# One routed-expert and spectral kernel: VectorE adds the linear part from PSUM, ScalarE takes half of the second group norm, the mixing products change order, and the projection is copied out in two halves

## The chip, the cores and the metric

The kernel runs on 1 core of one Trainium2 chip. The metric is the device time of one execution in microseconds, less is better. Five engines work side by side and meet at semaphores: TensorE (PE; its weight loads are PEld in the profile), VectorE (DVE), ScalarE (ACT), GpSimd (POOL) and SyncE (SP), which starts most transfers. Every engine carries out its own instructions in the order of the program.

## What is computed

The input `x` is 4 x 96 x 32 x 32 float32. Two layers follow each other, each behind a group norm (32 groups of 3 channels) and each added to its input:

1. Layer 0 sends every pixel to 2 of 8 experts (softmax of a 1x1 projection, top 2). An expert is a layer norm over the channels, a 1x1 convolution to 384, a 3x3 depthwise convolution, gelu, and a 1x1 convolution back to 96.
2. Layer 1 is spectral:

```
x1 = conv1x1(gn, 24 channels);  x_0, x_05, x_1 = its three groups of 8
Fre = frft2d(x_05, 0.5);  mag, pha = |Fre|, angle(Fre)
mag_out = W_mag (mask1 * conv3x3(mag * mask1) + mask2 * (W_f (mag * mask2)))   # with biases
pha_out = W_pha pha + b
ifrft = |frft2d(mag_out * exp(i pha_out), -0.5)|
fre = rfft2(x_1);  mo, po = W |fre| + b, W angle(fre) + b
x_1o = irfft2(mo * exp(i po));  x_0o = W_0 x_0 + b_0
out = x + conv2_w [x_0o, ifrft, x_1o]
```

The part of the output that comes from `x_0` is linear in the normed input: conv2, conv_0 and conv1 fold into one 96 x 96 matrix (`fold2`) and a bias (`bias2`). It is called the linear part below.

## The kernel before, in words

**Up to 490 us.** The first group norm, the routing and the folding of the expert weights take the first fifth. Then 71 tiles of 128 routed pixels run through gather, turn, hidden layer and projection (TensorE line 848 is the common matmul helper). Nothing of this is touched by the change.

**The second layer, from about 474 us.** Channels lie on 96 partitions, and the 4096 pixels along the free dimension in the order column, image, row. The residual x1 lies partly in `hood` (the first 3072 pixels) and partly in `tail`; `residual(at, n)` (L285) picks. The function `group_norm(1, ...)` of VectorE (L1190) takes statistics (L1195, L1199), passes twice through a small matmul and once through GpSimd for the power -1/2 (`root`, L518), then writes the normed `gn` with 16 instructions at L1222: four quarters of 8 columns, four images each; each quarter raises `gn_ready`.

TensorE projects `gn` column by column into PSUM (L1069 to L1073): 32 products of 128 moving columns, which fill all eight banks. One ScalarE copy (L771) brings the 16 spectral channels to `u`. Two transforms follow (L1077, L1083) with ScalarE copies between (L777 to L784), and give `re` and `im`. VectorE makes the angle of 128 x 512 values out of them with 14 instructions (L1461 to L1475), while GpSimd squares (L628 to L631) and ScalarE takes root and arctangent (L791, L793). Behind them TensorE runs the convolution (L1108), then `pmix` (phase mixing, bank 5), `rmix` (mixing of the rfft part, bank 6) and `mmix` (magnitude mixing, bank 7). VectorE adds the phase bias (L1488), waits until ScalarE has copied `rmix` (L800, L801), reduces all angles to one turn (L1491 to L1496) and raises `angle_ready`; ScalarE takes sine and cosine (L807, L809) and copies the amplitudes (L812); VectorE multiplies (L1500, L1501) and raises `yc_ready`. TensorE transforms back (L1140, L1149), and after squares and roots `mix` is turned and projected in eight groups (L1158 to L1177), added to the residual at L1512 and stored.

**The linear part.** `linear(g)` on TensorE (L1093) multiplies `fold2` by 512 columns of `gn`, eight times, into the banks of `LIN_BANK`: groups 0 to 3 behind the second transform, 4 and 5 behind `mmix`, 6 and 7 once `angle_ready` is up. ScalarE copies each group to `lin` with the bias (L788), between its other work. GpSimd adds `lin` to the residual (L644) and raises `lin_added`, which VectorE awaits in the last loop (L1511). The banks are written again behind `lin_copied`: bank 3 for group 5 (L1095), the banks of the back transform (L1137, L1147).

Of the kernel before, what the change touches and what calls it, by code (L numbers as in the profile page):

```python
# [14 lines left out]
P = B * H  # L15
# [8 lines left out]
GL = 4  # L24
# [126 lines left out]
def program(nc, x, gain, ln_b, w1, dw, bdw, w2, b2, wg, bg, conv1, conv1_t, conv0_t, conv0_b, conv2_t,  # L151
# [6 lines left out]
    with ctx:  # L158
# [10 lines left out]
        def sem(name):  # L169
            return ctx.enter_context(nc.semaphore(name))  # L170

        def part(region, at, shape, parts=128):

            v = region[0:parts, at:at + int(np.prod(shape))]
            if len(shape) == 2:
                v = v.rearrange("p (a b) -> p a b", b=shape[1])
            elif len(shape) == 3:
                v = v.rearrange("p (a b c) -> p a b c", b=shape[1], c=shape[2])
            return v
# [105 lines left out]
        def residual(at, n):  # L285
            if at < X_EARLY:
                return x_early[:, at:at + n]
            return x_late[:, at - X_EARLY:at - X_EARLY + n]
# [4 lines left out]
        lin = part(tail, y_at, [TOK], C)  # L293
# [24 lines left out]
        def more(shape, parts=128):  # L318
            used[0] += int(np.prod(shape))
            return part(tail_rest, used[0] - int(np.prod(shape)), shape, parts)  # L320
# [15 lines left out]
        bias2 = more([1], C)  # L336

# [38 lines left out]
        lin_ready, lin_copied, lin_added = sem("lin_ready"), sem("lin_copied"), sem("lin_added")  # L376
# [29 lines left out]
        def columns(t):  # L406

            return t.rearrange("c (w p) -> c w p", p=P)
# [7 lines left out]
        BANDS_EARLY = 2  # L416
        HOT_POOL = 3
# [81 lines left out]
        def _(pool):  # L499
# [141 lines left out]
            for g in range(NG):  # L641
                pool.wait_ge(lin_copied, g + 1)
                at = slice(g * 512, (g + 1) * 512)
                pool.tensor_tensor(residual(g * 512, 512), residual(g * 512, 512), lin[:, at], ALU.add).then_inc(lin_added, 1)  # L644


        @block.scalar
        def _(act):
# [110 lines left out]
            for g in range(NG):  # L759
                act.wait_ge(ld[f"y{g * YL // NG}"], 16 * TOP)  # L760
                for w in range(g * GW, (g + 1) * GW):
# [8 lines left out]
            act.wait_ge(u_ready, 1)  # L770
            act.activation(u.rearrange("p c w -> p w c"), ps[:, :, :].rearrange("p n (w c) -> p (n w) c", c=128)[:, :, 0:2 * CH],  # L771
                           ACT.Copy).then_inc(u_copied, 1)
# [13 lines left out]
            def linear(g):  # L786
                act.wait_ge(lin_ready, g + 1)
                act.activation(lin[:, g * 512:(g + 1) * 512], ps[0:C, LIN_BANK[g], :], ACT.Identity, bias=bias2[:, 0:1]).then_inc(lin_copied, 1)  # L788

# [4 lines left out]
            for g in range(4):  # L794
                linear(g)
# [7 lines left out]
            for g in range(4, 6):  # L803
                linear(g)
# [10 lines left out]
            for g in range(6, NG):  # L815
                linear(g)
# [29 lines left out]
        def _(pe):  # L846
# [222 lines left out]
            for w in range(W):  # L1069
                if w % (W // GL) == 0:  # L1070
                    pe.wait_ge(gn_ready, GL + w * GL // W + 1)
                last = mm(ps[:, w // 4, w % 4 * 128:(w % 4 + 1) * 128], columns(gn)[:, w, :], c1_sb[:, CH:])
            last.then_inc(u_ready, 1)  # L1073

            pe.wait_ge(ld["spectral"], 16)
            pe.wait_ge(u_copied, 1)
# [16 lines left out]
            def linear(g):  # L1093
                if g == 5:
                    pe.wait_ge(lin_copied, 3)  # L1095
                mm(ps[0:C, LIN_BANK[g], :], fold2, gn[:, g * 512:(g + 1) * 512]).then_inc(lin_ready, 1)
# [21 lines left out]
            for o in range(FCH):  # L1118
                for k in range(FCH):
                    last = mm(ps[:, 5, o * P:(o + 1) * P], mix_chunk(2, k, o), mp[:, k, 1, :], k == 0, k == FCH - 1)  # L1120
            last.then_inc(pmix_ready, 1)
            for o in range(FCH):
                for k in range(FCH):
                    last = mm(ps[:, 6, o * 2 * P:(o + 1) * 2 * P], mix_chunk(3, k, o),
                              mp[:, FCH + k, :, :].rearrange("p s r -> p (s r)"), k == 0, k == FCH - 1)
            last.then_inc(rmix_ready, 1)
            pe.wait_ge(comb_ready, 1)
# [4 lines left out]
            for g in range(4, 6):  # L1132
                linear(g)
            pe.wait_ge(angle_ready, 1)
            for g in range(6, NG):
                linear(g)
            pe.wait_ge(lin_copied, 4)  # L1137
# [9 lines left out]
            pe.wait_ge(lin_copied, NG)  # L1147
# [33 lines left out]
        def _(dve):  # L1181
# [8 lines left out]
            def group_norm(n, src, dst, arrived):  # L1190
# [27 lines left out]
                dve.wait_ge(rstd_out, n + 1)  # L1218
                for q in range(GL):
                    at = slice(q * W // GL, (q + 1) * W // GL)  # L1220
                    for b in range(B):
                        last = dve.tensor_scalar(columns(dst)[:, at, b * H:(b + 1) * H],  # L1222
                                                 columns(src(q * TOK // GL, TOK // GL))[:, :, b * H:(b + 1) * H],
                                                 gmean[:, n, b:b + 1], grstd[:, n, b:b + 1], ALU.subtract, ALU.mult)
                    last.then_inc(gn_ready, 1)
# [263 lines left out]
            step(last)  # L1489
            dve.wait_ge(rmix_copied, 1)  # L1490
# [10 lines left out]
            dve.tensor_tensor(yc[:, :, 1, :], amp, sin_t, ALU.mult).then_inc(yc_ready, 1)  # L1501
            dve.wait_ge(s2_ready, 1)
# [57 lines left out]
```

## Time and profile before

| | us |
|---|---|
| Median of 3 runs | 575.84 |
| Lowest and highest of them | 575.12, 581.09 |
| The profiled execution | 577.94 |
| Its span, first to last instruction | 576.0 |
| PE, DVE, ACT, POOL busy | 470.9, 406.0, 197.6, 232.0 |

The span is what the rows of the trace add up to; the execution that was profiled took 1.94 us more than its span and 2.1 us more than the median of the three runs. The stretch before 490 us and the last 86 us have different limits, so the busy shares of the whole span say little on the change. Rows carry the line of the source, the engine, the operation, and `out<-in`.

### The profile page before, as it was taken

To read this page: it belongs to the slowest core of one execution; us is meant where nothing else is said; L and a number is where in the kernel's file an instruction comes from. 1 tells how busy PE (TensorE), PEld (TensorE's weight loads), DVE (VectorE), ACT (ScalarE), POOL (GpSimd) and SP (SyncE) were. 2 spreads that over 40 slices of the span, in tenths; PEclk is the share of its full clock that TensorE was granted. 3 is DMA by queue.
4 is the path that set the end of the run, shared out by engine and by line. 5 is a ranking of instruction groups with operands and counts; after the bars stand their busy time and mean duration, and the time that the engine had idled before them with its cause. 6 is when DMAs were issued, how large, how long until landed. Compare 5 with 4: busy or idle time off the path is not lost.

```text
span 576.0 us, 10033 instructions
## 1 busy us (share of the span) xinstructions
PE 470.9 (82%) x2704; PEld 423.7 (74%) x2705; DVE 406.0 (70%) x675; ACT 197.6 (34%) x475; POOL 232.0 (40%) x259
## 2 busy tenths in 40 slices
PE   0667767259999999999999999999999945297574
PEld 0666656159999999999999999999999933285442
DVE  4798899757777777777777777777777617838634
ACT  0145674313333333333333233323333206024254
POOL 0414735223444443443344334434443259925330
PEclk9997886769999999999999999999999986587779
DMA  8507700467777666555655666666665435000003
GB/s 220 171 0 165 167 2 2 118 168 215 207 205 207 200 194 203 199 198 194 200 199 199 199 199 199 199 199 199 200 198 170 120 121 215 1 1 0 0 1 110
DMA packets 58256, 85.89 MB, mean 149 GB/s; under 512 B 8388, under 2 KB 49476, under 8 KB 58006
## 3 DMA queue, kind: packets, MB, share of 16 engines
q1 hardware_dynamic: 49540, 50.29, 29.3%
q0 software_dynamic: 7952, 35.23, 20.0%
q8 instruction: 13, 0.21, 0.2%
q10 hardware_dynamic: 738, 0.05, 0.1%
q14 instruction: 13, 0.11, 0.1%
HBM read 42.84 MB, written 10.13 MB: 92 GB/s over the span
## 4 chain that ended last, share of the span: by engine, by line
PE 68%; DVE 20%; DMA 4%; issue 2%; POOL 2%; ACT 2%; SPq 1%; DVEq 0%; POOLq 0%
PE ps L848 62%; PE ps L975 4%; DVE arena L1320 3%; DMA k_early<-in_const 2%; DVE hood L1241 2%; DVE arena L1222 1%; DVE tile_e L1337 1%; DMA hood<-hood 1%; PE ps L910 1%; DVE stats L1195 1%; DVE arena L1327 1%; DVE tvar L1254 1%; PE ps L1162 1%; DMA hood<-hoods,src_idx 1%; DVE tail L1494 1%
## 5 line engine op out<-in xcount | busy, mean ns | idle before, releaser
L848 PE MATMUL ps<-wt_parts,hood_parts 128*128 x852 | 186.7, 355 | 15.6 <-DVE hood_parts L1423 15.6
L848 PEld LDWEIGHTS ps<-wt_parts,hood_parts 128*128 128x128 f32 x852 | 144.7, 191 | 16.7 <-issue 16.1
L571 POOL DMA_INDIRECT mixed<-loop_sb,dst_idx x71 | 70.1, 987 | 176.2 <-DVE loop_sb L1413 172.2
L1407 DVE STREAM_TRANSPOSE ps<-hood 128x896 f32<-128x896 f32 x71 | 130.5, 1838 | 13.7 <-DMA hood<-hood 8.6
L732 ACT ACTIVATE loop_sb<-ps 128x384 f32<-128x384 f32 x71 | 34.9, 491 | 223.6 <-PE ps L848 223.6
L1417 DVE COPY loop_sb<-ps 128x384 f32<-128x384 f32 x71 | 39.6, 558 | 67.5 <-PE ps L975 67.3
L848 PE MATMUL ps<-wt_high,hood_parts 128*128 x284 | 73.3, 339 | 0.0
L848 PEld LDWEIGHTS ps<-w_sb,loop_sb 128*128 128x128 f32 x426 | 58.5, 191 | 19.6 <-issue 1.0
L566 POOL DMA_INDIRECT hood<-hoods,src_idx x48 | 47.7, 994 | 35.7 <-DMA hood<-hood 16.6
L848 PE MATMUL ps<-w_sb,loop_sb 128*128 x426 | 57.2, 270 | 0.7 <-DVE loop_sb L1417 0.7
L848 PE MATMUL ps<-wt_whole,loop_sb 128*128 x142 | 57.3, 484 | 0.0
L848 PEld LDWEIGHTS ps<-wt_high,hood_parts 128*128 128x128 f32 x284 | 52.0, 189 | 0.0
L736 ACT ACTIVATE hood_parts<-ps 128x512 fp32r<-128x512 f32 x71 | 42.6, 599 | 21.8 <-DVE ps L1407 20.3
L1420 DVE TENSOR_TENSOR hood_parts<-ps,hood_parts 128x512 fp32r<-128x512 f32 x71 | 48.3, 681 | 1.6 <-ACT hood_parts L736 1.5
L848 PE MATMUL ps<-whole_parts,hood_parts 128*128 x142 | 48.0, 338 | 0.0
L975 PE MATMUL ps<-k_sb,loop_sb 128*128 128x128 f32 x213 | 34.9, 273 | 0.0
L910 PE MATMUL ps<-k_sb,hood 128*128 128x128 f32 x126 | 25.2, 331 | 11.7 <-DVE hood L1241 5.5
L1413 DVE TENSOR_TENSOR loop_sb<-ps,b_sb 128x96 f32<-128x96 f32 x71 | 18.1, 255 | 23.2 <-PE ps L848 22.9
L910 PEld LDWEIGHTS ps<-k_sb,hood 128*128 128x128 f32 x126 | 20.9, 213 | 15.2 <-DVE hood L1241 6.6
L848 PE MATMUL ps<-tail,tail_rest 128*128 128x256 f32 (+3 forms) x72 | 23.2, 481 | 9.8 <-DVE tail L1475 4.8
L566 POOL DMA_INDIRECT loop_sb<-hoods,src_idx x23 | 22.3, 970 | 17.9 <-DMA hood<-loop_sb 12.1
L1423 DVE TENSOR_TENSOR hood_parts<-ps,hood_parts 128x256 fp32r<-128x256 f32 x71 | 29.4, 414 | 0.0
(241 smaller groups left out, 653.8 us busy)
## 6 DMA issues: line engine op xcount, KB each, us to landing
hood<-hood SPq DMA_DIRECT2D x192, 112.0 KB
hood<-loop_sb SPq DMA_DIRECT2D x92, 112.0 KB
hoods<-turn SPq DMA_DIRECT2D x4, 1164.0 KB, 17.0
tail<-mixed SPq DMA_DIRECT2D x8, 384.0 KB, 6.1
arena<-in_x SPq DMA_DIRECT2D x4, 384.0 KB, 6.9
w_sb<-in_w SPq DMA_DIRECT2D x1, 1152.0 KB, 15.0
hood<-in_x SPq DMA_DIRECT2D x1, 1152.0 KB, 7.0
out<-hood SPq DMA_DIRECT2D x6, 192.0 KB, 2.1
```

The lines of the kernel that those rows point to most:

```text
L566: pool.indirect_dma_start(rows_sb[t % SLOT][:, 0:ROW], None, hoods[:, :], bass.IndirectOffsetOnAxis(ap=src_idx[:, t:t + 1], axis=0)).then_ ...
L571: pool.indirect_dma_start(mixed[:, :], bass.IndirectOffsetOnAxis(ap=dst_idx[:, t:t + 1], axis=0), res[:, t % RING, :], None).then_inc(scat ...
L732: act.activation(hid, ps[:, 4 + s % 2, 0:INNER], ACT.Gelu).then_inc(gelu_ready, 1)
L736: act.activation(hood_r[:, s % 2, 0:KA, :], first_bank, ACT.Copy).then_inc(hood_high, 1)
L848: return pe.matmul(o, lhsT, rhs, start=first, stop=last, **more)
L910: last = pe.matmul(ps[:, a, (k % KA) * 128:(k % KA + 1) * 128], v[:, k, :], ident, start=k % KA == 0, stop=k % KA == KA - 1 or k == KC - 1 ...
L975: last = pe.transpose(ps[:, 6, j * 128:(j + 1) * 128], hid[:, j * 128:(j + 1) * 128], ident)
L1407: dve.transpose(turned.rearrange("p (k i t) -> p t k i", k=KC, t=QUART), quarters_sb[s % TURN].rearrange("p (t j k) -> p t k j", t=QUART, ...
L1413: dve.tensor_tensor(res[:, (s - 3) % RING, :], ps[:, 7, 0:C], b2_sb[:, bass.ds(e, 1), :].rearrange("p a c -> p (a c)"), ALU.add).then_inc( ...
L1417: dve.tensor_copy(hid_t, ps[:, 6, 0:INNER]).then_inc(hid_copied, 1)
L1420: dve.tensor_tensor(hood_r[:, s % 2, KS:KS + KA, :], turned[:, 0:KA * 128].rearrange("p (k i) -> p k i", i=128), hood_r[:, s % 2, 0:KA, :] ...
L1423: dve.tensor_tensor(hood_r[:, s % 2, KS + KA:2 * KS, :], turned[:, KA * 128:KS * 128].rearrange("p (k i) -> p k i", i=128), hood_r[:, s % ...
```

## The change

VectorE takes over what ScalarE and GpSimd did for the linear part: one instruction per group reads the bank, adds bias and residual and writes the residual. Four groups are added right behind the phase bias (`LIN_EARLY`), four behind `yc_ready`. `lin` and `lin_copied` are gone; who waited for `lin_copied` now waits for `lin_added`. TensorE does `rmix` before `pmix`, and group 5 of the linear part now follows `angle_ready`. In the second group norm VectorE computes `tail_shift` = -mean * rstd, and ScalarE norms images 2 and 3 of each quarter with it, VectorE images 0 and 1. `u` is copied in two halves, the first while TensorE fills the other four banks.

```diff
+        tail_shift = more([B], C)
+        LIN_EARLY = 4
@@ gpsimd
-            for g in range(NG):
-                pool.wait_ge(lin_copied, g + 1)
-                at = slice(g * 512, (g + 1) * 512)
-                pool.tensor_tensor(residual(g * 512, 512), residual(g * 512, 512), lin[:, at], ALU.add).then_inc(lin_added, 1)
@@ scalar
-            act.wait_ge(u_ready, 1)
-            act.activation(u.rearrange("p c w -> p w c"), ps[:, :, :].rearrange("p n (w c) -> p (n w) c", c=128)[:, :, 0:2 * CH],
-                           ACT.Copy).then_inc(u_copied, 1)
+            act.wait_ge(shift_ready, 1)
+            for q in range(GL):
+                at = slice(q * W // GL, (q + 1) * W // GL)
+                for b in range(B // 2, B):
+                    last = act.activation(columns(gn)[:, at, b * H:(b + 1) * H],
+                                          columns(residual(q * TOK // GL, TOK // GL))[:, :, b * H:(b + 1) * H],
+                                          ACT.Identity, scale=grstd[:, 1, b:b + 1], bias=tail_shift[:, b:b + 1])
+                last.then_inc(gn_shared, 1)
+            for h in range(2):
+                at = slice(h * W // 2, (h + 1) * W // 2)
+                act.wait_ge(u_ready, h + 1)
+                act.activation(u[:, :, at].rearrange("p c w -> p w c"),
+                               ps[:, 4 * h:4 * h + 4, :].rearrange("p n (w c) -> p (n w) c", c=128)[:, :, 0:2 * CH],
+                               ACT.Copy).then_inc(u_copied, 1)
...
-            def linear(g):
-                act.wait_ge(lin_ready, g + 1)
-                act.activation(lin[:, g * 512:(g + 1) * 512], ps[0:C, LIN_BANK[g], :], ACT.Identity, bias=bias2[:, 0:1]).then_inc(lin_copied, 1)
...
-            for g in range(4):
-                linear(g)
...
-            for g in range(4, 6):
-                linear(g)
...
-            for g in range(6, NG):
-                linear(g)
@@ tensor
                     pe.wait_ge(gn_ready, GL + w * GL // W + 1)
+                    pe.wait_ge(gn_shared, w * GL // W + 1)
...
-            last.then_inc(u_ready, 1)
+                if at == W // 2 - 1:
+                    last.then_inc(u_ready, 1)
...
-            pe.wait_ge(u_copied, 1)
+            pe.wait_ge(u_copied, 2)
...
                 if g == 5:
-                    pe.wait_ge(lin_copied, 3)
+                    pe.wait_ge(lin_added, 3)
...
 -            for o in range(FCH):
-                for k in range(FCH):
-                    last = mm(ps[:, 5, o * P:(o + 1) * P], mix_chunk(2, k, o), mp[:, k, 1, :], k == 0, k == FCH - 1)
-            last.then_inc(pmix_ready, 1)
...
             last.then_inc(rmix_ready, 1)
+            for o in range(FCH):
+                for k in range(FCH):
+                    last = mm(ps[:, 5, o * P:(o + 1) * P], mix_chunk(2, k, o), mp[:, k, 1, :], k == 0, k == FCH - 1)
+            last.then_inc(pmix_ready, 1)
...
-            for g in range(4, 6):
-                linear(g)
+            linear(4)
             pe.wait_ge(angle_ready, 1)
+            linear(5)
             for g in range(6, NG):
                 linear(g)
-            pe.wait_ge(lin_copied, 4)
+            pe.wait_ge(lin_added, 4)
...
-            pe.wait_ge(lin_copied, NG)
+            pe.wait_ge(lin_added, NG)
@@ vector
+                if n == 1:
+                    dve.scalar_tensor_tensor(tail_shift, gmean[:, 1, :], -1.0, grstd[:, 1, :], ALU.mult, ALU.mult).then_inc(shift_ready, 1)
...
-                    for b in range(B):
+                    for b in range(B if n == 0 else B // 2):
...
             step(last)
+            def linear(g):
+                dve.wait_ge(lin_ready, g + 1)
+                dve.scalar_tensor_tensor(column_group(g), ps[0:C, LIN_BANK[g], :], bias2[:, 0:1], column_group(g),
+                                         ALU.add, ALU.add).then_inc(lin_added, 1)
+            dve.wait_ge(small_copied, 2)
+            for g in range(LIN_EARLY):
+                linear(g)
             dve.wait_ge(rmix_copied, 1)
...
             dve.tensor_tensor(yc[:, :, 1, :], amp, sin_t, ALU.mult).then_inc(yc_ready, 1)
+            for g in range(LIN_EARLY, NG):
+                linear(g)
```

## Rows read from the trace of the kernel before

**Rows 1.** Stretches: length, busy PE, PEld, DVE, ACT, POOL, then clock, DMA, GB/s.
```profile
0.00:490.00 490.00, 417.88 (x2476) 384.41 (x2477) 356.19 (x597) 169.73 (x425) 197.32 (x221) 0.94 0.57 172
490.00:576.00 86.00, 52.98 (x228) 39.31 (x228) 49.85 (x79) 27.88 (x50) 34.70 (x39) 0.77 0.06 19
```
**Rows 2.** Chain that ended last, in order of time: start us, us, what.
```profile
498.58 2.95 DVE tail L1222 x4
...
501.67 10.72 PE ps L848 x64
...
512.42 1.04 ACT tail L771
...
538.34 5.05 PE ps L848 x16
...
544.66 0.44 DVE tail L1491
...
550.18 8.55 PE ps L848 x20
```
**Rows 3.** Timeline, VectorE and GpSimd in the angle: start us, us, engine, line, operation.
```profile
530.65 6.35 POOL L644 TENSOR_TENSOR hood<-hood,tail 96x512 f32<-96x512 f32 x4 [3.56 <-ACT tail L788]
530.90 1.64 DVE L1471 SCALAR_TENSOR_TENSOR tail<-tail 128x512 f32<-128x512 f32 x1
537.59 0.69 DVE L1475 SCALAR_TENSOR_TENSOR tail<-tail 128x512 f32<-128x512 f32 x1
```
**Rows 4.** The same view, range reduction and what lies beside it.
```profile
545.58 4.03 DVE L1494 SCALAR_TENSOR_TENSOR tail<-tail 128x512 f32<-128x512 f32 x3
545.92 3.14 POOL L644 TENSOR_TENSOR hood<-hood,tail 96x512 f32<-96x512 f32 x2 [8.92 <-ACT tail L788]
```
**Rows 5.** Instructions of L1222, L1512 and L1488: count, ns min/median/max or busy us, mean ns.
```profile
L1222 DVE TENSOR_SCALAR tail<-hood,gmean,grstd x12: 692/702/1146, 498.6 to 506.2; 96x256 f32<-96x256 f32 x12
L1512 DVE TENSOR_TENSOR hood<-hood,ps x6: 678/683/684, 566.9 to 571.4; 96x512 f32<-96x512 f32 x6
L1488 DVE TENSOR_SCALAR tail<-ps,tail_rest 128x128 f32<-128x128 f32 x2 | 0.6, 347 | 0.7 <-PE ps L848 0.7
```
**Rows 6.** Timeline: small VectorE operations, ScalarE copies, products of the linear part.
```profile
495.75 0.16 DVE L1213 TENSOR_TENSOR gdev<-mv,gmean 96x4 f32<-96x4 f32 x1
495.94 0.49 DVE L1214 TENSOR_TENSOR gvar<-gdev 96x4 f32<-96x4 f32 x1
514.73 0.60 ACT L777 ACTIVATE tail<-ps 128x512 f32<-128x512 f32 x1 [1.28 <-PE ps L848]
515.22 0.38 ACT L778 ACTIVATE tail<-ps 128x256 f32<-128x256 f32 x1
520.12 3.67 PE L848 MATMUL ps<-tail,tail_rest 96*96 96x512 f32 x8 [0.75 <-ACT tail L784]
```
**Rows 7.** TensorE in chosen stretches: stretch, length, busy (instructions), granted clock, DMA.
```profile
512.40:513.60 1.20, 0.01 (x1) 1.00 0.00 0
525.90:527.10 1.20, 0.00 (x0) 0.50 0.00 0
533.60:535.90 2.30, 0.00 (x0) 1.00 0.00 0
536.00:538.30 2.30, 0.00 (x0) 0.50 0.00 0
```
**Rows 8.** The same view: pieces of four busy stretches at either clock.
```profile
501.67:508.67 7.00, 7.00 (x33) 0.50 0.00 0
508.67:512.39 3.72, 3.71 (x33) 1.00 0.00 0
538.34:542.75 4.41, 4.41 (x14) 0.50 0.00 0
550.18:553.62 3.44, 3.44 (x4) 0.50 0.00 0
```

**Rows 9.** Timeline, VectorE's next work behind `yc_ready`.
```profile
561.44 0.42 DVE L1503 TENSOR_TENSOR tail<-tail 128x256 f32<-128x256 f32 x1 [7.93 <-ACT tail L830]
```

More of the change, by code:

```diff
@@ L292, in program @@
         y_sb = part(tail, y_at, [TOP, W, C])
-        lin = part(tail, y_at, [TOK], C)
         mp = part(tail, y_at + TOK, [NCH, 2, P])
@@ L375, in program @@
         c2b_high, mix_high, mix_low = sem("c2b_high"), sem("mix_high"), sem("mix_low")
-        lin_ready, lin_copied, lin_added = sem("lin_ready"), sem("lin_copied"), sem("lin_added")
+        lin_ready, lin_added = sem("lin_ready"), sem("lin_added")
+        shift_ready, gn_shared = sem("shift_ready"), sem("gn_shared")
         squared, c1_padded = sem("squared"), sem("c1_padded")
@@ L1071, in _ @@
                     pe.wait_ge(gn_ready, GL + w * GL // W + 1)
+                    pe.wait_ge(gn_shared, w * GL // W + 1)
+                half_no, at = divmod(w, W // 2)
                 last = mm(ps[:, w // 4, w % 4 * 128:(w % 4 + 1) * 128], columns(gn)[:, w, :], c1_sb[:, CH:])
-            last.then_inc(u_ready, 1)
+                if at == W // 2 - 1:
+                    last.then_inc(u_ready, 1)
             pe.wait_ge(ld["spectral"], 16)
-            pe.wait_ge(u_copied, 1)
+            pe.wait_ge(u_copied, 2)
             for k in range(NCH):
@@ L1119, in _ @@
                 for k in range(FCH):
-                    last = mm(ps[:, 5, o * P:(o + 1) * P], mix_chunk(2, k, o), mp[:, k, 1, :], k == 0, k == FCH - 1)
-            last.then_inc(pmix_ready, 1)
-            for o in range(FCH):
-                for k in range(FCH):
                     last = mm(ps[:, 6, o * 2 * P:(o + 1) * 2 * P], mix_chunk(3, k, o),
```

## The prediction, made before the changed kernel ran

> **What bounds the kernel now.** I first cut the span at 490 us with the busy times by stretch [rows 1]. Before the cut TensorE is busy 418 of 490 us; the change touches nothing there. In the last 86 us no engine is busy for more than 53 us and the mean granted clock is 0.77: one chain passes between the engines. So I read the chain of waits in order of time [rows 2], where an edit pays only if it stands there: VectorE norms the first quarter (2.95 us), TensorE projects (10.72), ScalarE copies `u` (1.04), VectorE makes the angle up to 538.3, TensorE mixes (5.05), VectorE reduces the angles from 544.66, TensorE transforms back from 550.18. The linear part, which the change rebuilds, is not on it: ScalarE's copies and GpSimd's additions run beside.
>
> They cost all the same, and the timeline of VectorE and GpSimd shows where [rows 3, 4]. An operation on 128x512 with two SBUF inputs takes 0.69 us where GpSimd is idle (L1475), and 1.64 us beside GpSimd's additions (L1471). L1471 to L1474 are four such operations of 1.63 or 1.64 us, all but the end of the last inside GpSimd's four additions of 530.65 to 537.00. The three of L1494 sum to 4.03 us: the first starts before GpSimd does and takes 0.70, the other two 1.65 each.
>
> **The change, part by part.** Signs: minus is time won on the chain.
>
> *Start of the projection.* The first quarter takes 2.95 us now: four instructions, one of 1146 ns, the rest near 700 [rows 2, 5]. VectorE keeps two and gets the small shift instruction in front. Nearest to that are L1213 and L1214, also 96x4 with two SBUF inputs: 0.16 and 0.49 us [rows 6]. At best 0.17 + 0.70 + 0.65 = 1.5 us, at worst 0.65 + 1.15 + 0.65 = 2.45 us. ScalarE's two, by L778 (0.38 us each, [rows 6]), are done sooner. I take 0.5 + 0.70 + 0.65 = 1.85: **-1.1**, bounds -0.5 and -1.45. The other quarters come every 1.4 us or so while TensorE needs 1.9 to 3.4 for one, so from then on it waits for nothing, as now. The Trainium skill, SBUF — State Buffer, section "Who interferes with whom", speaks against this term: a VectorE instruction with two SBUF inputs waits for the whole of a GpSimd instruction that reads SBUF, and GpSimd is busy there. By that rule the shift instruction would tend to the upper bound, and the sum would be 0.6 us smaller.
>
> *Copy of `u`.* Half of it moves beside TensorE's second half. 512 elements cost 1.03 us; what halving the size gives is seen at L777 and L778, 0.60 against 0.38 us [rows 6]. The remaining half costs about 0.6: **-0.4**, bounds -0.2 and -0.5.
>
> *The angle.* GpSimd is idle from its mask products to the end. Four operations fall from a pitch of 1.66 to 0.72: **-3.8**. No other wait takes the place: L1471 follows its forerunner with no wait for the arctangent now, and TensorE has finished the convolution that L1479 reads by 533.6 [rows 7], while L1475 would end at 534.5. ScalarE is idle there, with or without L788.
>
> *The mixing products.* They take 5.05 us [rows 2], of which 4.41 at clock 0.50 [rows 8], as TensorE has stood still from 533.6 to 538.3 and its clock, still at 1.00 up to 535.9, has gone down to 0.50 [rows 7]. With the angle 3.8 us earlier it stands still for 1 us. Over the gap of 1.2 us at 512.4 the clock stayed at 1.00 [rows 7]. At the full clock a product of 128 columns goes by 0.12 us a record (31 records in 3.72 us, [rows 8]) and one of 256 by about twice that: 8 x 0.24 + 8 x 0.12 + 0.1 = 2.95: **-2.1**; bounds 0 (clock low again) and -2.2.
>
> *From the mixing to the range reduction.* Now `pmix` goes first, so the 1.27 us from 543.39 to 544.66 are ScalarE's four copies of `rmix`. In the new order these lie beside `pmix`, but VectorE now has on the path the two of L1488 (0.61 us, [rows 5]), with 0.05 between, and four additions. By L1512 one of 96x512 with an input in PSUM takes 0.68 us, and 0.60 from start to start in a row: 0.68 + 3 x 0.60 = 2.5. Together 3.2 - 1.27 = **+1.9**, the one real price of the change: VectorE goes through them in order, ahead of its wait for `rmix`, with all four products long ready. Bounds: +1.6, and +6 if each took the 1.65 us of L1471, which I exclude from the sum, as GpSimd is idle by then.
>
> *Range reduction.* Two of L1494 fall from 1.65 to 0.71: **-1.9** [rows 4].
>
> *Linear products behind the angle.* Three instead of two stand between `angle_ready` and the back transform. Now the two take 3.44 us at clock 0.50 [rows 8], and the chain runs on without a break from them to the back transform (8.55 us, 20 instructions, [rows 2]): what VectorE needs to raise `yc_ready` is already covered in full. The third costs 0.87 us at the full clock (3.67 us for eight records, two a product, [rows 6]) and 1.72 at the low one. As the time spent at the low clock is the same, it is work at the full clock that is added at the end: **+0.9**, bounds 0 and +1.7. Group 5 waits for `lin_added` 3, raised long before `angle_ready`.
>
> *At no cost.* Groups 4 to 7 of the additions (2.5 us) lie behind `yc_ready`, where VectorE now stands idle for 7.93 us until L1503 [rows 9]; if that cover failed they would hold the bank-3 product at most 1 us. The awaits of `lin_added` come no later than those of `lin_copied` did relative to that. No DMA and no SP instruction is added or moved.
>
> **Sum**: -1.1 - 0.4 - 3.8 - 2.1 + 1.9 - 1.9 + 0.9 = -6.5 us. The profiled execution took 577.94, which gives 571.4; it lies 2.1 above the median of the runs, so against 575.84 I expect 569.4, or 1.1% less. About 1% (5.8 us) is what a measurement of this kernel can tell from no change.
>
> **Rivals.**
> (1) *The clock does not follow the work.* TensorE's clock rose 7.0 us after its first product at 501.67, but 4.4 us after that at 538.34 [rows 8]. If it rises at a fixed moment, 1.1 us earlier at the start buys only 1.1 x (1 - 0.12 / 0.21) = 0.5, and if it falls in spite of the short gap, the mixing saves nothing: -6.5 + 0.6 + 2.1 = -3.8, 572.0 us. For it: the linear products end at 523.8 [rows 6] and by 525.9 the clock is at 0.50 [rows 7], after some 2 us. Against: it held over 1.2 us [rows 7]. The Trainium skill, TensorE: Matmul & The Clock Gate, section "What's actually happening", says that activity is judged on a time base that runs freely and does not restart with the work; the unequal rises here agree with it. Chance 0.2.
> (2) *The additions on VectorE cost more than the relief gives* (the other side). Its place is between L1488 and L1491, its price 1.9 us at 0.6 us an addition. If the slow operations of the angle are slow for another reason than GpSimd, 3.8 + 1.9 + 2.1 fall away and -1.5 + 1.9 + 0.9 = +1.3 remains: 577.1 us. With each addition at 1.65 us as well it is +5.5 to +6, 581.5. It decides for slower as soon as the relief of the two stretches is under 1.3 us of the expected 5.7. Against it speak six operations, each slow exactly while GpSimd runs, and L1475, 0.69 at once when it has ended. Chance 0.11, a third of it at the dear end.
> (3) *The stages win what I say, but the 490 us ahead move by as much as a few us either way*, as the three runs do among themselves (575.12 to 581.09): 566 to 574 us. Chance 0.12.
> The forecast itself has 0.57.
>
> **Chances and range.** The forecast lies barely beyond 1% (570.1): of its 0.57 some 0.42 is faster by over 1%, with 0.03 of rival 1 and 0.04 of rival 3. Faster 0.49, within 1% 0.46 (the rest of these, and most of rival 2), slower by over 1% 0.05. The bounds of the terms add up to -8.4 (567.4) and, with the mixing at the low clock, -1.4 (574.4); not all fall on one side. I give 566.8 to 573.8.
>
> **What would show it.** In the timeline after: no GpSimd instruction behind L638; L1471 to L1474 at 0.69 us, L1494 three times 0.70; the first products of `rmix` at clock 1.00 with some 3 us from first to last product of the mixing; four additions of 0.6 to 0.68 us just ahead of the range reduction; the projection starting about 1 us sooner after `grstd`; about 0.9 us more from `angle_ready` to the last product of the first back transform. It is wrong if L1471 stays above 1 us with GpSimd idle, if the additions take over 1 us each, or if the mixing still takes 5 us.

## The result

The changed kernel took 572.65 us (median of 12 runs, 570.26 to 576.77), the kernel before 577.0 (12 runs, 573.43 to 582.08). The ratio is 0.9942, with a 95% interval of 0.9917 to 0.9966: faster by 0.6%, or 3.4 us (2.0 to 4.8), where 6.5 us were forecast. The two medians lie further apart, 4.35 us; this text goes by the ratios and their intervals. Runs over 1.5% above the fastest of their kernel are left out of the ratios, as 580.56 us in the second comparison (11 runs of the changed kernel), which gave 0.9939 (0.9908 to 0.9970).

The profiled execution of the changed kernel happened to be the fastest of its twelve: 570.26 us, span 568.5, against a span of 576.0. Its chain of waits in order of time (start us, us, what), to be held against [rows 2]:

```profile
497.34 0.61 DVE tail_rest L1221
...
497.97 1.10 ACT tail L771 x2
...
499.21 10.09 PE ps L846 x64
...
509.32 0.61 ACT tail L778
...
531.02 2.90 PE ps L846 x16
...
534.59 2.72 DVE hood L1496 x4
...
537.67 0.44 DVE tail L1504
...
540.86 8.73 PE ps L846 x22
...
555.45 3.03 PE ps L1163 x16
```

The mixing takes 2.90 us instead of 5.05, and the four additions (L1496) now stand on the chain. The last row is one the prediction did not look at: the first turn of `mix` takes 3.03 us, where the same 16 products took 1.91 in the kernel before. The timeline of VectorE shows what became of the slow operations of [rows 3, 4]:

```profile
527.37 0.69 DVE L1474 SCALAR_TENSOR_TENSOR tail<-tail 128x512 f32<-128x512 f32 x1
528.82 0.69 DVE L1476 TENSOR_TENSOR tail<-tail 128x512 f32<-128x512 f32 x1
...
538.14 2.15 DVE L1506 SCALAR_TENSOR_TENSOR tail<-tail 128x512 f32<-128x512 f32 x3
```

All are at 0.69 us (0.72 from start to start) with GpSimd idle, and the three of the range reduction take 2.15 us instead of 4.03. Instructions by line (count, ns min/median/max, first and last start) show what the new work costs:

```profile
L1496 DVE SCALAR_TENSOR_TENSOR hood<-ps,tail_rest,hood x6: 737/738/747, 534.6 to 544.8; 96x512 f32<-96x512 f32 x6
L771 ACT ACTIVATE tail<-hood,tail_rest,grstd x6: 586/588/600, 498.0 to 500.4; 96x256 f32<-96x256 f32 x6
L1221 DVE SCALAR_TENSOR_TENSOR tail_rest<-gmean,grstd x1: 595/595/595, 497.3 to 497.3; 96x4 f32<-96x4 f32 x1
```

In this one execution the stretches that were edited come out near the sum. The span is 7.5 us shorter, but 1.2 us of that lie ahead of the power -1/2, where nothing was changed; from there on it is 6.3 us, in which 1.6 us lost in the last stretch are already counted. One execution was not the average, though. The table has the stretches of all profiles of the two kernels, each from the start of the instruction named to the start of the next (three of before: the one shown, and the runs p2_before and p4_before; four of after: the one shown, e1_again, p1_changed, p3_changed).

| Stretch, us | before | after | forecast of the difference | mean difference |
|---|---|---|---|---|
| power -1/2 done to projection | 3.12, 3.13, 3.12 | 1.90, 1.90, 1.90, 1.90 | -1.1 | -1.2 |
| to first transform | 11.92, 10.86, 10.59 | 10.85, 10.45, 10.08, 10.01 | -0.4 | -0.8 |
| to angle | 6.51, 6.51, 6.52 | 6.51, 6.51, 6.51, 6.52 | 0 | 0 |
| to mixing | 18.24, 18.22, 18.22 | 14.45, 14.45, 14.45, 14.45 | -3.8 | -3.8 |
| to range reduction | 6.32, 5.76, 5.61 | 6.21, 7.88, 7.89, 7.89 | -2.1 + 1.9 = -0.2 | **+1.6** |
| to TensorE behind `angle_ready` | 5.52, 5.52, 5.52 | 3.63, 3.62, 3.63, 3.63 | -1.9 | -1.9 |
| to the sum of squares | 11.26, 10.98, 10.90 | 11.44, 12.08, 11.88, 11.84 | +0.9 | +0.8 |
| to first turn of `mix` | 3.16, 3.16, 3.15 | 3.15, 3.16, 3.14, 3.15 | 0 | 0 |
| to the end of the last addition | 8.62, 8.59, 8.62 | 10.19, 12.16, 12.37, 12.40 | 0 | **+3.2** |

The stretches without a TensorE burst in them repeat to 0.02 us, those with one do not. Of these the two in bold miss their forecast, by 1.8 and 3.2 us. The mean differences add up to -2.1 us, so these seven profiles show somewhat less of a gain than the 3.4 us of the twelve runs, and somewhat too large a shortfall.

### The profile page after: what moved, and what is told of

The parts are those of the page before. It is cut to its first block, busy times and chain, and to the rows that moved or that the text cites. A ratio compares the mean times of both kernels' runs of the same rounds, so it can differ in the third digit from the quotient of the medians.

```text
span 568.5 us, 10032 instructions
## 1 busy us (share of the span) xinstructions
PE 470.1 (83%) x2704; PEld 421.3 (74%) x2705; DVE 401.8 (71%) x676; ACT 197.2 (35%) x476; POOL 219.8 (39%) x251
## 4 chain that ended last, share of the span: by engine, by line
PE 67%; DVE 20%; DMA 5%; issue 3%; ACT 2%; POOL 2%; SPq 1%; DVEq 0%; POOLq 0%
PE ps L846 61%; PE ps L973 4%; DVE arena L1323 3%; DMA k_early<-in_const 2%; DVE hood L1244 2%; DVE arena L1225 1%; DMA hood<-loop_sb 1%; DVE tile_e L1340 1%; DMA hood<-hood 1%; PE ps L1163 1%; DVE stats L1196 1%; PE ps L908 1%; DVE arena L1330 1%; DVE tvar L1257 1%; DMA hood<-hoods,src_idx 1%
## 5 line engine op out<-in xcount | busy, mean ns | idle before, releaser
L973 PEld LDWEIGHTS ps<-k_sb,loop_sb 128*128 128x128 f32 x213 | 27.4, 140 | 2.5
```

What stands on the lines that cost most here:

```text
L973: last = pe.transpose(ps[:, 6, j * 128:(j + 1) * 128], hid[:, j * 128:(j + 1) * 128], ident)
```

## The experiments

All ratios are against the kernel before on the same chip, with 95% intervals; 0.01 of a ratio is 5.8 us. "Unread products" are matmuls into a free bank whose result nobody reads.

### The changed kernel again, and more profiles of both kernels

**e1_again**, no edit.

> The changed kernel once more. Theory A (the steps cost what the chain of waits says, and executions differ by the moments at which TensorE's clock rises and falls): from the end of the power -1/2 to the end of the span it takes 68 to 73 us in this profile too, the difference to the first profile lies in stretches at clock 0.50, and the ratio to the kernel before is 0.990 to 0.995. Theory B (the shortfall against the forecast lies ahead of 490 us, in work that was not changed): the last stretch takes 71.2 us as in the first profile and what differs lies ahead of it.

Measured: 0.9939. In its profile the last stretch took 12.16 us and the mixing with what follows 7.88, at a clock that fell in either. The start of the statistics lay at 488.8 us against 487.8, so some of the spread is ahead of the second layer, but most of the 5 us between the two spans is in the table above: theory A.

**p1_changed** and **p3_changed**, no edit to the changed kernel; **p2_before** and **p4_before**, no edit to the kernel before. One profile each.

> The changed kernel, a further profile. Theory A2: from the first turn of mix to the last addition 10 to 13 us, at clock 0.50 for some part, as in its two profiles so far. Rival C (chance): 8.6 us.

> The kernel before, a further profile. Theory A2: 8.6 us from the first turn of mix to the last addition. Rival C: 10 us or more.

> The changed kernel again, for the count. Theory A2: 10 to 13 us in the last stretch. Rival C: 8.6 us.

> The kernel before again, for the count. Theory A2: 8.6 us in the last stretch. Rival C: 10 us or more.

Measured: 12.37 and 12.40 us in the last stretch of the changed kernel, 8.59 and 8.62 in that of the kernel before. TensorE in four stretches of p1_changed (stretch, length, busy, granted clock, DMA, GB/s):

```profile
528.50:529.50 1.00, 1.00 (x11) 1.00 0.00 0
529.60:531.40 1.80, 0.03 (x1) 1.00 0.00 0
531.50:535.00 3.50, 3.50 (x9) 0.54 0.00 0
558.04:570.41 12.37, 11.13 (x40) 0.54 0.29 86
```

The same view of p2_before, its last stretch:

```profile
562.65:571.24 8.59, 6.83 (x40) 1.00 0.40 124
```

In p1_changed the convolution ended at full clock at 529.6, TensorE stood still for 1.9 us, and the clock fell 0.3 us after the mixing had begun at 531.50. The last stretch begins in the same way. Microsecond by microsecond (stretch, length, busy, granted clock, DMA, GB/s) p1_changed reads there:

```profile
557.00:558.00 1.00, 0.00 (x0) 1.00 0.00 0
558.00:559.00 1.00, 0.96 (x9) 1.00 0.00 0
559.00:560.00 1.00, 1.00 (x7) 0.55 0.00 0
560.00:561.00 1.00, 1.00 (x4) 0.50 0.00 0
```

So the clock is still at 1.00 at the end of the pause and in the first products, and falls while TensorE is at work: in the four profiles of the changed kernel 0.5, 1.2, 1.1 and 1.1 us into the last stretch, and in the three with a slow mixing 0.7, 0.3 and 0.2 us into the mixing. In the last stretch the same 40 products keep TensorE busy for 11.13 us at clock 0.54 where they took 6.83 at 1.00. Piece by piece the chains of p1_changed and then of p2_before read:

```profile
531.50 4.58 PE ps L846 x16
...
536.75 2.72 DVE hood L1496 x4
...
558.04 2.60 PE ps L1163 x16
560.64 0.67 PE ps L846
561.31 0.98 PE ps L1163 x4
```

```profile
562.65 1.91 PE ps L1162 x16
564.55 0.39 PE ps L848
564.95 0.55 PE ps L1162 x4
```

A round of turn and projection is 1.65 us instead of 0.94. The chain of the last loop runs over TensorE at either clock, so every round carries that price.

### The two stretches held at full clock, one by one

**e8_last_warm**: in the changed kernel, ahead of the last turn.

```diff
+            def warm(bank, n, width=384):
+                for _ in range(n):
+                    mm(ps[:, bank, 0:width], ident, k_sb[:, 0:width])
...
+            warm(7, 3)
             pe.wait_ge(mix_high, 2)
```

> The changed kernel with three such products only, behind the last back transform and ahead of the last turn. Theory A: the stretch from the first turn of mix to the last addition takes 8.6 us in this profile, as in the kernel before, where the changed kernel took 10.2 and 12.2; 1.5 to 2 us less than the changed kernel, ratio to the kernel before 0.989 to 0.992. Rival (those two profiles were chance and the last stretch costs both kernels the same on average): under 0.7 us less.

Measured: 0.9895 (0.9869 to 0.9922), median 570.15: 0.0047 or 2.7 us less than the changed kernel. The last stretch, same view:

```profile
555.97:564.60 8.63, 6.86 (x40) 0.95 0.39 123
```

**e9_before_last_warm**: the same edit in the kernel before.

> The kernel before with three unread products ahead of the last turn and no other change. Theory A2 (the changed kernel loses to the clock in its last stretch what the kernel before mostly does not): under 1.3 us less than the kernel before, ratio 0.998 to 1.001, where the same products gained the changed kernel 0.5%. Rival C (both kernels lose alike there, so the last stretch does not explain the shortfall): 2.5 us less, ratio 0.994 to 0.997.

Measured: 0.9996 (0.9969 to 1.0023), with 8.59 us in the stretch. The kernel before had nothing to win there, and the changed kernel 2.7 us. That speaks against rival C, whose range of ratios ends where this interval begins.

**x1_mix_warm**: in the changed kernel, between convolution and mixing.

```diff
+            warm(5, 2)
             pe.wait_ge(pha_ready, 1)
```

> The changed kernel with two unread products between the convolution and the mixing, the last stretch as changed. Theory A2: from the first mixing product to the range reduction 6.2 us, as in the first profile of the changed kernel, not 7.9; 1 to 2 us less than the changed kernel, unless the last stretch moves too; ratio to the kernel before 0.990 to 0.993. Rival: the clock falls later instead and nothing is won, 0.994.

Measured: 0.9923 (0.9897 to 0.9948), 6.10 us from the first mixing product to the range reduction, where three of four profiles of the changed kernel have 7.9. The unread products ended a little late and held the mixing up by 0.2 us (14.67 us from the start of the angle, not 14.45), so 1.6 us are won in this profile. By the ratio it is about 1 us less than the changed kernel, and the intervals overlap: a gain is not shown by the times alone.

**x2_mix_last_warm**: both edits.

> The changed kernel with two unread products ahead of the mixing and three ahead of the last turn. Theory A2: the forecast's sum is reached, 6.5 us less than the kernel before or a little more, ratio 0.986 to 0.990, both stretches at 6.2 and 8.6 us in the profile. Rival (something else is missing too): 0.991 or more.

Measured: 0.9880 (0.9848 to 0.9912), median 568.45, with both stretches as expected. TensorE from the first mixing product to the end of group 4, and in the last stretch:

```profile
530.95:535.60 4.65, 4.64 (x26) 1.00 0.00 2
555.01:563.64 8.63, 6.86 (x40) 1.00 0.39 123
```

The two-by-two table in us against the kernel before: neither -3.4, mixing -4.4, last stretch -6.1, both -6.9. With both clocked terms as the forecast assumed them, the forecast 6.5 us are there. The interval of x2_mix_last_warm lies clear of the changed kernel's (0.9917 to 0.9966), so it is shown that the two stretches together hold the missing 3 us. How they share it is less sharp: 2.7 us for the last stretch with an interval that just touches that of the changed kernel, about 1 us for the mixing with one that overlaps it.

### What each part is worth

**e4_norm_only**: the kernel before with the shared group norm and the halved copy, the linear part as it was.

```diff
-                    for b in range(B):
+                    for b in range(B if n == 0 else B // 2):
...
-            act.wait_ge(u_ready, 1)
+            for h in range(2):
+                act.wait_ge(u_ready, h + 1)
```

> Only the group norm is shared and u copied in two halves, everything on the linear part is as before. Theory A: 1.5 us less than the kernel before, ratio 0.9974; in the trace the projection starts 1.2 us sooner behind the power -1/2 and the transform 0.4 us sooner behind the projection. Rival (a clock that does not follow gives back part of it): 0.5 us less, ratio 0.999.

Measured: 0.9947 (0.9929 to 0.9965), 3.1 us where 1.5 were expected. The projection starts 1.90 us behind the power, as foreseen; the rest of its profile (10.40 to the first transform, 8.61 at the end) lies within what the kernel before shows. The size of this result is above both theories and I can't say why. Of the forecast 6.5 us 1.5 were for this half of the edits and 5.0 for the other, so with what follows the shortfall lies all in the linear part and the mixing order.

**e3_linear_only**: the changed kernel with the norm and the copy as before.

```diff
-                    for b in range(B if n == 0 else B // 2):
+                    for b in range(B):
```

> Only the linear part and the mixing order are changed, the group norm is VectorE's alone and u is copied in one piece. Theory A: 1.5 us more than the changed kernel; the mixing products at clock 1.00 and L1474 to L1477 near 0.69 us as in the changed kernel; 0.993 to 0.997 of the kernel before. Rival (the two groups of edits help each other through the clock): 2.5 us or more above the changed kernel.

Measured: 0.9973 (0.9951 to 0.9995), 1.6 us, so 1.9 us above the changed kernel, at the edge between the two. VectorE's slow operations were at 0.69 us here, in e4_norm_only still at 1.63 (timeline of VectorE, e3_linear_only and then e4_norm_only):

```profile
530.34 0.69 DVE L1461 SCALAR_TENSOR_TENSOR tail<-tail 128x512 f32<-128x512 f32 x1
```

```profile
529.14 1.63 DVE L1489 SCALAR_TENSOR_TENSOR tail<-tail 128x512 f32<-128x512 f32 x1
```

e3_linear_only takes both GpSimd's additions and ScalarE's copies away. Which of the two slowed VectorE is seen in the kernel before (timeline, ScalarE):

```profile
529.91 2.39 ACT L788 ACTIVATE tail<-ps,tail_rest 96x512 f32<-96x512 f32 x4
```

The copies ended at 532.30, while VectorE stayed at 1.63 us an operation up to 537.55, as long as GpSimd was adding [rows 3]. So GpSimd is the cause of the slow operations. The linear part relieves VectorE of 5.7 us and brings 1.6 in the end: the additions, the third product and the clock take the rest back. In this kernel's one profile the last stretch was at 8.60 us, but the one from `angle_ready` to the sum of squares at 12.42.

**e2_order_back**: the changed kernel with `pmix` ahead of `rmix`, one block of three lines moved.

```diff
+                    last = mm(ps[:, 5, o * P:(o + 1) * P], mix_chunk(2, k, o), mp[:, k, 1, :], k == 0, k == FCH - 1)
+            last.then_inc(pmix_ready, 1)
...
             last.then_inc(rmix_ready, 1)
-                    last = mm(ps[:, 5, o * P:(o + 1) * P], mix_chunk(2, k, o), mp[:, k, 1, :], k == 0, k == FCH - 1)
-            last.then_inc(pmix_ready, 1)
```

> The changed kernel with pmix ahead of rmix again, the rest as changed. Theory A: VectorE then has the phase bias and its four additions (3.3 us) beside rmix (1.9 us) and ScalarE's four copies (1.2 us) instead of behind both products: from the first mixing product to the first range reduction 4.2 us instead of 6.3, so 2 us less than the changed kernel, 0.987 to 0.991 of the kernel before. Rival (the order of the two products makes no difference, as what counts is the sum of TensorE's work): the same as the changed kernel within 0.5 us. Rival of the change's own order (putting rmix first hides ScalarE's copies): 1.2 us more than the changed kernel.

Measured: 0.9890 (0.9846 to 0.9933), 2.8 us less than the changed kernel, median 568.93. Timeline:

```profile
532.84 0.61 DVE L1491 TENSOR_SCALAR tail<-ps,tail_rest 128x128 f32<-128x128 f32 x2 [0.44 <-PE ps L846]
533.49 2.72 DVE L1496 SCALAR_TENSOR_TENSOR hood<-ps,tail_rest,hood 96x512 f32<-96x512 f32 x4
535.56 0.37 ACT L802 ACTIVATE tail<-ps,tail_rest 128x128 f32<-128x128 f32 x1 [9.14 <-PE ps L846]
536.73 0.43 DVE L1503 TENSOR_SCALAR tail<-tail 128x512 f32<-128x512 f32 x1 [0.52 <-ACT tail L803]
```

The additions (533.49 to 536.21) lie beside `rmix` and ScalarE's copies, and VectorE even waits 0.52 us for ScalarE. The stretch takes 5.76 us although the mixing products took 4.57 in this profile; with them at 4.58 it took 7.89 in p1_changed. With the new order the additions stand behind everything; the swap that hides ScalarE's 1.15 us exposes VectorE's 3.3. With VectorE doing the additions the old order is the better one in the trace; in the times the two intervals overlap by a little (up to 0.9933 here, from 0.9917 in the changed kernel).

**e10_fifth_ahead**: the changed kernel with group 5 ahead of the wait.

```diff
-            pe.wait_ge(angle_ready, 1)
             linear(5)
+            pe.wait_ge(angle_ready, 1)
```

> The changed kernel with group 5 of the linear products ahead of the wait for angle_ready, so that two and not three stand between it and the back transform. Theory A2: the back transform ends 0.9 us sooner behind angle_ready, and as it then stands to the clock as before, the last stretch is at 1.00 more often: 1 to 3 us less than the changed kernel, ratio to the kernel before 0.989 to 0.993. Rival (only the work counts): 0.9 us less or nothing.

Measured: 0.9885 (0.9851 to 0.9918), median 570.1: 3.3 us less than the changed kernel, in the range of theory A2. The two intervals only just touch, so the gain may be anything from 0.9 to 5.7 us, and the rival, the 0.9 us of work alone, is not clearly excluded. The execution that was profiled was the slowest of its seven (576.3), and had the last stretch all at the low clock:

```profile
558.22:571.56 13.34, 12.11 (x40) 0.50 0.26 80
```

A gain is shown; that it comes from a last stretch more often at full clock is not, as the one profile shows the opposite.

### Unread products in all idle stretches

**e5_before_warm**: the kernel before with unread products in all of TensorE's idle stretches of the second layer.

```diff
+            for q in range(XL - 1):
+                pe.wait_ge(stat_done, q + 1)
+                warm(5, 1)
+                warm(5, 1, 192)
             group_norm(1)
+            warm(5, 4)
...
+            warm(7, 3)
             pe.wait_ge(kron_ready, 4 * FCH + 2)
...
+            warm(5, 5)
             pe.wait_ge(pha_ready, 1)
...
+            pe.wait_ge(lin_copied, 1)
+            warm(1, 4)
             pe.wait_ge(angle_ready, 1)
...
+            warm(7, 3)
             pe.wait_ge(mix_high, 2)
```

> The kernel before with products added that nobody reads, in TensorE's idle stretches of the second layer (beside the statistics, ahead of the projection, the convolution, the mixing and the last turn), so that its clock has no reason to fall. Theory A (executions differ by the clock in the last 80 us): the clock stays at 1.00 from the projection on, the projection takes 7.7 us instead of 10.7, the mixing 2.9 instead of 5.05, the back transform 7.2 instead of 8.6: 6 to 7 us less than the kernel before, ratio 0.988 to 0.990, and runs spread less than the 2.2 us (standard deviation) of the kernel before. Theory B (the spread and the shortfall are made ahead of 490 us): the stretches shorten alike, but the spread stays.

Measured: 0.9985 (0.9956 to 1.0014), a miss: nothing won, and the runs spread as before (standard deviation 2.1 us against 1.7 of the kernel before in the same comparison). So theory A's 6 to 7 us are out. TensorE in its profile:

```profile
526.50:533.50 7.00, 7.00 (x42) 1.00 0.00 0
533.60:536.40 2.80, 0.00 (x0) 1.00 0.00 0
537.58:543.50 5.92, 5.92 (x19) 0.50 0.00 0
```

The convolution went at full clock, was done earlier by that, and the five unread products behind it ended at 533.5, four microseconds before the mixing could begin: the mixing ran at 0.50. A stretch made faster where VectorE sets the end only lengthens the pause behind it. The products under the statistics delayed the mean besides (9.98 us from the first statistics to the power's end, 9.55 in the kernel before). The spread that did not shrink gives theory A's other half, that the clock of the second layer makes the executions of one kernel differ, no support; as the clock was not held throughout, it does not refute it either.

**e6_after_warm**: the changed kernel with such products, two instead of four ahead of the projection, none ahead of the mixing, five in bank 1 behind `lin_added` 1.

> The changed kernel with the same kind of products. Theory A: the clocked terms of the sum fall out (mixing -2.1, the third linear product +0.9), and -1.2 - 0.4 - 3.8 + 2.1 - 1.9 = -5.2 us against the kernel before with such products remains; about 566 us, ratio to the kernel before 0.979 to 0.983. Theory B: the distance to the kernel before with such products is that of the two plain kernels, 3.5 to 4.3 us.

Measured: 0.9831 (0.9794 to 0.9867), median 567.64, 9.8 us less than the kernel before. Against e5_before_warm it is 8.9 us, where theory A had 5.2 and theory B 3.5 to 4.3: neither held. In its profile the mixing was still slow (7.90 us to the range reduction), and the gain lay behind it: 13.52 us from the range reduction to the sum of squares, where the changed kernel takes 15.1 to 15.7, and 8.60 in the last stretch.

**e7_back_warm**: e6_after_warm with `pmix` first.

> The changed kernel with such products and with pmix ahead of rmix again. Theory A: from the first mixing product to the range reduction 4.5 us instead of 6.2, so 1.7 us less than the changed kernel with such products, ratio to the kernel before 0.976 to 0.980, the fastest so far. Rival (the gain of the old order was the clock's and is gone when it is held): no difference to the changed kernel with such products.

Measured: 0.9827 (0.9802 to 0.9852), median 566.71. The stretch behind the first mixing product is 5.77 us against 7.90 in the profile of e6_after_warm, but not the 4.5 us expected, as the clock fell 0.4 us into the mixing here too. The ratios are the same within their intervals: inconclusive on the order once the clock is held elsewhere.

### Faster than both

**e11_back_fifth_last**: e2_order_back, e10_fifth_ahead and e8_last_warm together.

> The changed kernel with pmix ahead of rmix, group 5 ahead of angle_ready, and three unread products ahead of the last turn. Theory A2: against the changed kernel -2 (order), -0.9 (group 5), -2 to -2.6 (last stretch): about 567.5 us, ratio to the kernel before 0.980 to 0.986. Rival (these gains are the same gain): not under 0.989, where each alone stands.

Measured: 0.9861 (0.9824 to 0.9898), median 568.7. Lower than each alone (0.9885 to 0.9895) by 1.4 to 2 us, but the interval reaches from theory A2's range to where each stands alone, so it does not tell whether the gains are partly the same gain.

**e12_all_ahead_warm**: e7_back_warm with groups 5 to 7 ahead of the angle.

```diff
             linear(4)
-            pe.wait_ge(lin_added, 1)
-            warm(1, 5)
-            pe.wait_ge(angle_ready, 1)
             linear(5)
+            pe.wait_ge(rmix_copied, 1)
             for g in range(6, NG):
                 linear(g)
+            warm(1, 5)
```

> The changed kernel with pmix ahead of rmix, groups 5 to 7 ahead of angle_ready, and unread products in all idle stretches of TensorE's second layer. Theory A2: behind angle_ready only the wait for yc_ready (3.4 us) and the back transform at clock 1.00 (3.9 us) remain, 7.3 us where the changed kernel took 8.7; ratio to the kernel before 0.977 to 0.981, the fastest. Rival: the idle stretch ahead of yc_ready lets the clock fall, 9 us or more there, and the same time as without moving the groups (0.983).

Measured: 0.9803 (0.9759 to 0.9847), median 566.78, the lowest run 562.63. In its chain the back transform stands behind `yc_ready` alone:

```profile
545.08 3.71 PE ps L847 x16
```

It is the fastest kernel here by the ratio, 2% below the kernel before and 1.4% below the changed one, though not clear of e7_back_warm, whose median is the same (566.71). Nor do the profiles show a gain from moving the groups: in e7_back_warm the three products behind `angle_ready` took 2.82 us at full clock and were done at 543.00, `yc_ready` came at 543.5, and the back transform started at 543.65, also for 3.71 us. From the range reduction to the sum of squares it is 13.53 us there and 13.54 here. At full clock these products are covered by the wait for `yc_ready`.

## Why the prediction was wrong, point by point

- **Start of the projection**, -1.1 forecast, -1.2 in every profile. That the sum came out is in part luck. The shift instruction took 0.595 us and not 0.5, and ended when GpSimd's instruction beside it did (497.30 + 0.62 against 497.34 + 0.59). By the Trainium skill, SBUF — State Buffer, section "Who interferes with whom", a VectorE instruction with two SBUF inputs contends with a GpSimd instruction that reads SBUF; the trace agrees. ScalarE's two took 0.59 us each and not the 0.38 of L778: they were not done sooner, as the prediction had it, but were the last that TensorE waited for.
- **Copy of `u`**, -0.4: the copy on the path takes 0.61 us instead of 1.04. Right. (The stretch it lies in has a mean of -0.8, as TensorE's projection is in it.)
- **The angle**, -3.8, and **the range reduction**, -1.9: right to 0.1 us in every profile. GpSimd's additions were what slowed VectorE.
- **The mixing products**, -2.1: the step that failed first. "With the angle 3.8 us earlier it stands still for 1 us" took the end of the convolution from one execution in which TensorE's clock had risen late in it, 5.3 us after its first product. In the first profile of the changed kernel it was so too, and the pause was 1.1 us. In the three others the clock rose 4.1 to 4.6 us after the first product, the convolution ended earlier, the pause was 1.9 us, and the clock fell 0.2 to 0.7 us into the mixing: products forecast at 2.95 us took 2.90 once and 4.6 three times. The base of the term was a single execution as well: 5.05 us before, but 4.48 and 4.34 in p2_before and p4_before. So the means differ by 0.5 us and not by 2.1. Rival 1 named the fall and had 0.2.
- **Four additions on the path**, +1.9: the stretch from the end of the mixing to the range reduction took 3.3 us where 3.2 were summed, with 2.72 and not 2.5 for the four additions (738 ns each, not 0.68). Right within 0.2 us. What I did not ask is whether the order of the products still served once these were there; with the old order they cost nothing (e2_order_back).
- **Third linear product**, +0.9: +0.8 on the mean, +0.2 in the profile shown. Right for a low clock; at full clock throughout (e7_back_warm) the three products are covered and cost nothing.
- **The last stretch**, no term at all, and no reason given: the step that failed most. The prediction's sum goes no further than the first back transform and so puts everything behind it at nothing. It was 8.6 us at full clock in the kernel before and became 11.8 on average, with no instruction of it changed. The pause of TensorE ahead of it is 3.3 us in both kernels. The clock then stays up in all three profiles of the kernel before, and falls 0.5 to 1.2 us into the stretch in all four of the changed one. e8_last_warm prices it at 2.7 us, and e9_before_last_warm shows that the kernel before had nothing to win there.
- **Rival 2** (the slower side) did not come: the additions cost 0.74 us and the relief was all there.
- **Rival 1**, 572.0 us or -3.8, lies near what was measured, for another sum. Its mixing term came in three of four profiles; its weak gain at the start did not (-1.2 and -0.8 on the mean in the first two stretches), and the last stretch, the larger loss, is not in it. In the same way 572.65 us lies in the given range of 566.8 to 573.8 although no bound in it stands for the last stretch.
- **The bounds** do not add up as given: the lower ones make -8.25 and not -8.4, and with the mixing at the low clock, the additions at their +1.9 and the others at their upper bounds it is -2.8 (573.0) and not -1.4 (574.4).
- **What a measurement can tell** was put at 1%; twelve runs gave an interval of 0.25% to either side, so that 0.6% is clear of no change.

Why the clock survives the same pause in one kernel and not in the other stays open. In the profile of before TensorE's clock rose at 556.4 and its products ended at 561.3, in that of after it rose at 545.8 and they ended at 552.1, so the pause stands differently to the last rise, 4.9 against 6.3 us behind it. That alone does not decide: in e10_fifth_ahead it stood 4.7 us behind, much as in before, and the clock fell within the pause, at 557.1; in e3_linear_only it was 5.4, and the clock stayed up. The Trainium skill, TensorE: Matmul & The Clock Gate, section "What's actually happening", has activity judged on a time base that does not restart with the work. By that the outcome of a pause would depend on when it falls; no run here varies that alone. The result of e4_norm_only stays open too.

## What to carry to other kernels

In a chain that passes between engines, price each stretch of TensorE at both clocks, the ones that are not edited too, and read which clock it has from several profiles before one is taken as the rule: a term that repeats to 0.02 us and one that moved by up to 3.8 us without an edit look alike in a single trace. Taking GpSimd's two-input work away from beside VectorE's shortens VectorE's operations by what they show over their uncontended time; what of that reaches the end depends on the clock behind them. When work is moved onto an engine in the path, look again at the order in which its inputs arrive.

## What the runs showed that I had not expected

- A pause of TensorE of 1.9 us was followed by a fall to clock 0.5 just 0.3 us into the next burst (p1_changed), while one of 3.3 us was survived three times in the kernel before. The clock can fall while TensorE is at work: in e10_fifth_ahead it was still up after a pause of 3.5 us, and fell 1.0 us into the mixing.
- Three unread products (about 2 us of TensorE's idle time) were worth 2.7 us in the changed kernel (interval 0.6 to 4.8) and nothing in the kernel before.
- Unread products in all idle stretches of the kernel before gained nothing, and did not hold its clock everywhere: the convolution that ended sooner left a longer pause, and the mixing behind it took 5.50 us, where the kernel before had 4.34 to 5.05.
- ScalarE's norm instruction with scale and bias from SBUF took 588 ns on 96x256, where its plain copy of 128x256 out of PSUM took 380. The halved copy of `u`, also 128x256 out of PSUM, took 600 (L778 of the changed kernel), so the shape alone does not give the time.
